# Score and maximum paired across the halves of TensorE's rows, three places for probabilities, and two copies moved

## What was changed

Maxima and scores are sent one by one: a score on one side stands beside a maximum on the other. In a half step the order is now score of side 0, maximum of side 1, PV, maximum of side 0, score of side 1; before, it was both maxima, both scores, PV. The probabilities have three places, and PV lags by up to two steps: the halves of a step's PV stand in the second half of the next step and in the first half of the one after. The undivided PV of a unit's first step stands where its second half would. The copy of o comes one step later. At the start, ScalarE's copy of `dn_y` stands ahead of the wait for the stored q, the loads of q and the copies of the ones.

```diff
--- before.py
+++ after.py
@@ -161,7 +161,7 @@
         qx = sb("qx", [P, NG, 2, QH], FP32R)
         kx = sb("kx", [P, NG, 2, N], FP32R)
         vst = sb("vst", [P, 2, KT, NG, HG, VW])
-        pr = sb("pr", [P, 4, 2, QH])
+        pr = sb("pr", [P, 6, 2, QH])
         mx = sb("mx", [P, 2, 2, 2 * QT, 2])
         negm = sb("negm", [P, 32])
         mt = sb("mt", [P, 32])
@@ -653,6 +653,8 @@
                 act.wait_ge(part2_ready if n == 1 else part1_ready, parts_of(1))
                 act.dma_start(q_dram[0, 0, :, :, n].rearrange("g s e j t -> (e j) (g s) t"),
                               qkp[:, 0, n % 2, 0:QH].bitcast(FP32)).then_inc(q_stored[0], 16)
+            act.wait_ge(setup_mm, 2)
+            nc.scalar.copy(dn_y[:, 1, :], ps[:, 4, :]).then_inc(setup_copied, 1)
             act.wait_ge(q_stored[0], QST)
             for side in range(2):
                 for rep in range(PARTS):
@@ -666,8 +668,6 @@
                 nc.scalar.copy(kx[rows, 1:NG, :, :].rearrange("p g j t -> p g (j t)"),
                                kx[rows, 0:1, :, :].rearrange("p g j t -> p g (j t)").bitcast(FP32)
                                .to_broadcast([ROWS - PROD, NG - 1, 2 * N])).then_inc(ones_copied, 1)
-            act.wait_ge(setup_mm, 2)
-            nc.scalar.copy(dn_y[:, 1, :], ps[:, 4, :]).then_inc(setup_copied, 1)
 
             def read_piece(n):
                 (kind, half), b = PIECES_OF_BATCH[n % NPIECES], n // NPIECES + 1
@@ -706,11 +706,11 @@
             for s in range(TOTAL):
                 for n in range(HG):
                     act.wait_ge(exp_scores, HG * s + n + 1)
-                    if n == 0 and s > 1:
-                        act.wait_ge(pv_done, s - 1)
-                    nc.scalar.activation(pr[:, 2 * (s % 2) + n // 2, n % 2, :],
+                    if n == 0 and s > 2:
+                        act.wait_ge(pv_done, s - 2)
+                    nc.scalar.activation(pr[:, 2 * (s % 3) + n // 2, n % 2, :],
                                          ps[:, SCORE_BANKS[scores.place("s", s, n)], :], ACT.Exp).then_inc(exp_done, 1)
-                    if n == 1 and s % STEPS == 0 and s > 0:
+                    if n == 1 and s % STEPS == 1 and s > 1:
                         copy_o(s // STEPS - 1)
                 if piece_at(s + LEAD) is not None:
                     read_piece(piece_at(s + LEAD))
@@ -1032,43 +1032,42 @@
                     by, count = before
                     pe.wait_ge({"max": max_read, "exp": exp_done, "piece": piece_read}[by], count)
 
-            def max_pair(c, k):
+            def max_side(c, k, side):
                 u, r = c // STEPS, c % STEPS
                 g, j, t = u % NG, r // QT, r % QT
-                if c == STEPS and k == 0:
-                    pe.wait_ge(ones_copied, 2)
-                    pe.wait_ge(zeros_ready, 4)
-                if r == 0 and k == 0:
-                    pe.wait_ge(q_loaded[g], LOAD * (u // NG + 1))
-                    if u // NG % 2 == 0:
-                        pe.wait_ge(k_loaded[g], LOAD * (u // (2 * NG) + 1))
-                place_read(maxima.before("max", c, k))
+                if side == 1:
+                    if c == STEPS and k == 0:
+                        pe.wait_ge(ones_copied, 2)
+                        pe.wait_ge(zeros_ready, 4)
+                    if r == 0 and k == 0:
+                        pe.wait_ge(q_loaded[g], LOAD * (u // NG + 1))
+                        if u // NG % 2 == 0:
+                            pe.wait_ge(k_loaded[g], LOAD * (u // (2 * NG) + 1))
+                    place_read(maxima.before("max", c, k))
                 banks = ps[:, MAX_BANKS[maxima.place("max", c, k)], :]
-                for side in range(2):
-                    nc.tensor.matmul(banks[:, side, :], side_rows(qx, SROWS, side)[:, g, j, t * P:(t + 1) * P],
-                                     side_rows(kx, SROWS, side)[:, g, j, k * 512:(k + 1) * 512],
-                                     start=True, stop=True).then_inc(max_scores, 1)
-
-            def score_pair(s, j):
+                nc.tensor.matmul(banks[:, side, :], side_rows(qx, SROWS, side)[:, g, j, t * P:(t + 1) * P],
+                                 side_rows(kx, SROWS, side)[:, g, j, k * 512:(k + 1) * 512],
+                                 start=True, stop=True).then_inc(max_scores, 1)
+
+            def score(s, n):
                 u, kt = s // STEPS, s % STEPS
-                g = u % NG
-                if kt == 0 and j == 0:
+                g, j, side = u % NG, n // 2, n % 2
+                if kt == 0 and n == 0:
                     pe.wait_ge(m_loaded[u % 2], MLOAD * (u // 2 + 1))
-                for side in range(2):
-                    place_read(scores.before("s", s, 2 * j + side))
-                for side in range(2):
-                    nc.tensor.matmul(ps[:, SCORE_BANKS[scores.place("s", s, 2 * j + side)], :],
-                                     side_rows(kx, ROWS, side)[:, g, j, kt * P:(kt + 1) * P],
-                                     side_rows(qx, ROWS, side)[:, g, j, :],
-                                     start=True, stop=True).then_inc(exp_scores, 1)
+                place_read(scores.before("s", s, n))
+                nc.tensor.matmul(ps[:, SCORE_BANKS[scores.place("s", s, n)], :],
+                                 side_rows(kx, ROWS, side)[:, g, j, kt * P:(kt + 1) * P],
+                                 side_rows(qx, ROWS, side)[:, g, j, :],
+                                 start=True, stop=True).then_inc(exp_scores, 1)
 
             def weigh_v(s, part):
+
                 u, kt = s // STEPS, s % STEPS
                 b, g = u // (2 * NG), u % NG
-                if kt == 0 and part == 1:
+                if s < 0 or (kt == 0 and part == 0):
                     return
                 t = slice(0, QH) if kt == 0 else slice(part * QH // 2, (part + 1) * QH // 2)
-                if part == 0:
+                if part == 0 or kt == 0:
                     pe.wait_ge(exp_done, HG * (s + 1))
                 if kt == 0:
                     pe.wait_ge(o_bank_free, u + 1)
@@ -1076,9 +1075,9 @@
                         pe.wait_ge(piece_split, splits_before(piece_of("v", b, 1) + 1))
                 for h in range(HG):
                     last = nc.tensor.matmul(ps[32 * h:32 * h + VW, 5, t], vst[:, b % 2, kt, g, h, :],
-                                            pr[:, 2 * (s % 2) + h // 2, h % 2, t],
+                                            pr[:, 2 * (s % 3) + h // 2, h % 2, t],
                                             start=(kt == 0), stop=(kt == STEPS - 1 and part == 1))
-                if kt == 0 or part == 1:
+                if part == 1:
                     last.then_inc(pv_done, 1)
 
             def make_piece(n):
@@ -1160,27 +1159,27 @@
                     project_out(n // 3 - 1)
 
             for c in range(LEAD):
-                max_pair(c, 0)
-                max_pair(c, 1)
+                for k in range(2):
+                    for side in (1, 0):
+                        max_side(c, k, side)
                 if piece_at(c) is not None:
                     make_piece(piece_at(c))
             for s in range(TOTAL):
-                if s + LEAD < TOTAL:
-                    max_pair(s + LEAD, 0)
-                score_pair(s, 0)
-                if s > 0:
-                    weigh_v(s - 1, 0)
-                if s + LEAD < TOTAL:
-                    max_pair(s + LEAD, 1)
-                score_pair(s, 1)
-                if s > 0:
-                    weigh_v(s - 1, 1)
+                for j in range(2):
+                    score(s, 2 * j)
+                    if s + LEAD < TOTAL:
+                        max_side(s + LEAD, j, 1)
+                    weigh_v(s - 2 + j, 1 - j)
+                    if s + LEAD < TOTAL:
+                        max_side(s + LEAD, j, 0)
+                    score(s, 2 * j + 1)
                 if s == TOTAL - 1:
                     project_out(2)
                     transpose_x1(0)
                 if piece_at(s + LEAD) is not None:
                     make_piece(piece_at(s + LEAD))
                 beside_attention(s - (TOTAL - 11))
+            weigh_v(TOTAL - 2, 1)
             weigh_v(TOTAL - 1, 0)
             weigh_v(TOTAL - 1, 1)
```

## What the kernel has to compute

```python
x = x + layernorm(attn(layernorm(x)))          # x: (4, 1024, 128)
x = x + layernorm(ffn(layernorm(x)))           # butterfly weights, exact gelu

def attn(x):                                   # H = 16 heads of d = 8
    q, k, v = split(x @ W_qkv + b_qkv)
    energy = einsum('bqhe,bkhe->bqhk', q, k)
    a = softmax(energy, axis=-1) / sqrt(128)
    return einsum('bihv,bvhd->bihd', a, v).reshape(B, N, E) @ W_out + b_out
```

## Where the time went without the edit

| what | us |
|---|---|
| median of 3 runs | 867.04 (866.89 to 867.27) |
| the profiled execution's own time | 866.02 |
| span of the profiled execution | 864.2 |
| PE busy, share | 771.4, 89% |
| DVE busy, share | 709.0, 82% |
| ACT busy, share | 655.2, 76% |
| POOL busy, share | 259.7, 30% |
| reductions of the maxima (L840), 512 | 622.3 busy, 91.2 idle before them, 80.9 of it released by L1048 |
| exponentials (L711), 1024 | 556.5 busy, 95.3 idle before them, 94.5 of it released by L1060 |
| loads of qx and of kx, issue to landing | 3.1 and 4.3 |

### Its profile

The page is one execution under the profiler, slowest core; times in us unless marked ns, Lnnn a source line. Parts: engine busy times, 40 slices in busy tenths (PEclk is TensorE's granted clock), DMA queues, the critical chain, the costliest instruction groups (busy, mean ns, idle before and its releaser), DMA issues.

```text
span 864.2 us, 17436 instructions
## 1 busy us (share of the span) xinstructions
PE 771.4 (89%) x6564; PEld 344.6 (40%) x6564; DVE 709.0 (82%) x954; ACT 655.2 (76%) x1201; POOL 259.7 (30%) x327
## 2 busy tenths in 40 slices
PE   4178999999999999999999999999999999899995
PEld 2033333333333343333333433333333333346874
DVE  6487899999998878999998789999999999456672
ACT  2504888888888878888888888888888888777674
POOL 5512433633333458443301210000000000023664
PEclk9557999999999999999999999999999999999999
DMA  7921111163231102453300002422200001010101
GB/s 195 157 61 35 37 43 44 43 189 67 44 67 44 44 20 91 138 138 86 52 23 15 13 13 69 115 44 43 44 19 19 20 19 34 8 39 31 46 25 49
DMA packets 35540, 49.33 MB, mean 57 GB/s; under 512 B 13955, under 2 KB 23428, under 8 KB 34438
## 3 DMA queue, kind: packets, MB, share of 16 engines
q1 hardware_dynamic: 31074, 37.07, 18.4%
q0 software_dynamic: 2592, 9.44, 3.3%
q10 hardware_dynamic: 1796, 1.76, 0.8%
HBM read 32.25 MB, written 15.99 MB: 56 GB/s over the span
## 4 chain that ended last, share of the span: by engine, by line
PE 83%; ACT 8%; issue 4%; DVE 4%; POOL 1%; DMA 1%; ACTq 0%; POOLq 0%; DVEq 0%
PE ps L1078 32%; PE ps L1048 22%; PE ps L1060 18%; ACT pr L711 5%; PE ps L1203 3%; PE ps L1197 2%; DVE mx L840 2%; PE ps L1099 2%; ACT kx L666 1%; PE ps L1004 1%; PE ps L1140 1%; PE ps L1009 1%; DMA q_parts<-qkp 1%; PE ps L1127 1%; POOL rs L593 0%
## 5 line engine op out<-in xcount | busy, mean ns | idle before, releaser
L840 DVE TENSOR_REDUCE mx<-ps 128x2 f32<-128x1024 f32 x512 | 622.3, 1224 | 91.2 <-PE ps L1048 80.9
L711 ACT ACTIVATE pr<-ps 128x512 f32<-128x512 f32 x1024 | 556.5, 595 | 95.3 <-PE ps L1060 94.5
L1078 PE MATMUL ps<-pr,vst 128*9 128x256 f32 (+1 forms) x3840 | 311.6, 396 | 0.0
L1048 PE MATMUL ps<-kx,qx 62*128 62x512 f32 x1024 | 259.2, 505 | 28.1 <-ACT dn_y L670 19.0
L1060 PE MATMUL ps<-qx,kx 64*128 64x512 f32 x1024 | 225.2, 424 | 44.8 <-ACT pr L711 44.7
L1048 PEld LDWEIGHTS ps<-kx,qx 62*128 62x128 f32 x1024 | 98.0, 189 | 253.9 <-issue 206.0
L1060 PEld LDWEIGHTS ps<-qx,kx 64*128 64x128 f32 x1024 | 109.2, 184 | 95.0 <-ACT pr L711 73.8
L551 POOL CAST mparts<-mt 128x32 fp32r<-128x32 f32 x32 | 6.7, 211 | 415.9 <-DVE mt L855 415.9
L1078 PEld LDWEIGHTS ps<-pr,vst 128*9 128x9 f32 x3840 | 57.0, 88 | 118.5 <-issue 62.3
L692 ACT COPY osb<-ps 128x512 f32<-128x512 f32 x32 | 18.8, 586 | 24.4 <-PE ps L1078 24.4
L1203 PE MATMUL ps<-wdn,wst 128*128 128x128 f32 x256 | 32.6, 278 | 0.8 <-ACT wst L729 0.8
(11 more groups left out here) (102 smaller groups left out, 393.9 us busy)
## 6 DMA issues: line engine op xcount, KB each, us to landing
kx<-k_parts SPq DMA_DIRECT2D x64, 128.0 KB, 4.3
qx<-q_parts SPq DMA_DIRECT2D x124, 64.0 KB, 3.1
q_parts<-qkp SPq DMA_DIRECT2D x21, 256.0 KB, 5.4
wst<-L_ffn_up_weights POOLq DMA_DIRECT2D x9, 512.0 KB, 4.3
wst<-L_ffn_down_weights POOLq DMA_DIRECT2D x9, 512.0 KB, 4.1
k_parts<-qkp SPq DMA_DIRECT2D x8, 512.0 KB, 4.9
o_sums<-osb SPq DMA_DIRECT2D x128, 18.0 KB
o_in<-o_sums SPq DMA_DIRECT2D x16, 144.0 KB
```

The source lines that it names most:

```text
L711: nc.scalar.activation(pr[:, 2 * (s % 2) + n // 2, n % 2, :], ps[:, SCORE_BANKS[scores.place("s", s, n)], :], ACT.Exp).then_inc(exp_done, 1)
L840: nc.vector.tensor_reduce(mx[:, c // STEPS % 2, :, c % STEPS, k], ps[:, MAX_BANKS[maxima.place("max", c, k)], :], AX.X, ALU.max).then_inc( ...
L1048: nc.tensor.matmul(banks[:, side, :], side_rows(qx, SROWS, side)[:, g, j, t * P:(t + 1) * P], side_rows(kx, SROWS, side)[:, g, j, k * 512: ...
L1078: last = nc.tensor.matmul(ps[32 * h:32 * h + VW, 5, t], vst[:, b % 2, kt, g, h, :], pr[:, 2 * (s % 2) + h // 2, h % 2, t], start=(kt == 0) ...
```

## Timing with the edit

Run time went up by 4.2%.

| kernel | median us | lowest to highest | ratio to before, 95% interval |
|---|---|---|---|
| before | 867.01 | 866.89 to 867.27 | 1 |
| changed | 903.43 | 902.79 to 905.11 | 1.0423 (1.0405 to 1.0441) |

The change made the kernel slower by 36.4 us. The profiled execution of the changed kernel took 902.9 us by its own time and spans 901.1 us; that of before spans 864.2 us, so the two traces differ by 36.9 us and can stand for the times.

A forecast was written before the change was run, and what follows sets the result against it. The prediction took TensorE and VectorE as nearly level in attention, with little slack on VectorE. Start minus 8, unit ends minus 32, steady cycle plus 41 and tail minus 4 gave minus 3: 864 us, from 840 to 886.

The forecast's parts named there:

- The mechanism: Steady cycle: PV between one reduction's two maxima makes a half step 1.335 us instead of 1.25, plus 41 us.
- The start: Start of attention: with dn_y copied ahead of the ones, maxima start at 30.1 instead of 38.35, minus 8 us.
- The unit ends: End of each unit: copying o a step later cuts VectorE's 1.55 us starvation to about 0.5, minus 32 us.
- The tail: Last 13 steps, without maxima: single scores with three places for probabilities save about 4 us.
- The way to the other side: Steady cycle: the chain through PV costs 0.04 us more a half step, plus 19 us, ending at 883 us.

## Afterwards

### Why the prediction was wrong

The main cause of the slower time is where PV stands: the change put it between the two maxima that one reduction reads. (Maxima are the products that VectorE reduces, PV is the product of the probabilities with v, and a half step is two maxima for one reduction, two scores and half of a PV; 16 of them are a unit.) These maxima have only two places. A reduction must end before the first maximum for its place may start; then TensorE has PV next in its program, and only then the second maximum, and only then can the next reduction of that place start. That loop measured 2.79 us for two half steps, 1.395 each, against 1.243 us before. Moving PV behind the half step's last score, with nothing else altered, took the time from 903.43 to 820.17 us.

- **The mechanism was foreseen, its size was not.** The prediction put the loop at 2.67 us, 1.335 us a half step, plus 41 us in all. It measured 1.395 us, and over 486 half steps (1.395 - 1.243) x 486 is plus 74 us. This is the step that failed. Nearly all of it is one term: from the load of the first maximum to PV the prediction had 0.32 us; it measured 0.42 us. In the trace of the kernel before, the first weights of a pair of scores load 0.45 us ahead of PV; 0.32 would put the second load 0.13 us behind the first, for which the prediction had no row. The two loads of a pair take 0.21 us together where one alone takes 0.18: the second starts about 0.03 us after the first, which gives 0.42. The other terms held: 1.28 us from reduction to load as read, 0.55 through PV as read, 0.54 from the second maximum to the reduction where 0.52 was read. An error of 0.12 us in the loop is counted 243 times, 29 us; the rest of the difference is that the old cycle was 1.243 us and not 1.25.
- **The start was overrated.** Copying `dn_y` ahead of the 10.64 us of ones was to let the maxima start 8 us earlier. It gave 2.3 us (38.35 to 36.09). The prediction took 3.1 us for a load of q to land, the median of the whole run. These four loads took 5.5 to 8.8 us: between 20 and 40 us, 3.49 MB are on their way at 174 GB/s, against 55 GB/s over the span, and by their packets the 16 DMA engines are full (share 1.01). The trace of the kernel before already had the same loads at 5.8 to 8.8 us. The stage has its own price, and the page's median is not it.
- **The unit ends came out as said, in part by luck.** Minus 32 us was forecast, from a hole of 1.55 us in VectorE's work shrinking to 0.5. The hole is 0.5 us now, the copy of o waits 0.9 us in all instead of 24.4, and 31 times 1.0 us is minus 31 us. But with the new order alone and the copy of o where it was, the hole was already down to about 1.0 us beyond the usual idle time, and that copy waited 0.18 us a unit instead of 0.77. So part of the gain came with the slower cycle and not with the later copy. In the fast cycle, with the old order and the rest of the change kept, the hole went from 1.54 to 0.72 us.
- **The tail brought less.** Minus 4 us was forecast for the steps without maxima; behind the last unit's row maximum the trace is 0.8 us shorter.
- **The sum.** Forecast were minus 8, minus 32, plus 41, minus 4, which is 864 us. Measured are about minus 2, minus 31, plus 74 and minus 1, plus 40, where the traces differ by 36.9. The 3 us left over are the error of these estimates: most units without pieces of the next batch's projections grew by 1.34 us (21.47 to 22.81) and not by 1.4, and three in a row with pieces by 2.8 us together (71.36 to 74.12). In the forecast gains of 44 us and a loss of 41 cancelled, so its sign hung on about 0.01 us in the loop (3 us over 243 loops). The way to the other side that the prediction named, a chain through PV 0.04 us longer a half step, is what happened, at 0.06 us.
- **Was it the loop, or TensorE?** With the order of TensorE's work unchanged and a quarter of each reduction left out (0.27 us shorter), the loop fell by 0.26 us to 2.53 and the time to 842.64 us. With scores and maxima still alternating over the halves but PV outside, the cycle was 1.21 to 1.22 us. And in the changed kernel itself TensorE took 1.23 us for the half step in which it waited for nothing, 1.56 for the one in which it waited for VectorE. The clock granted to TensorE was 1.00 of full speed, its level of 2.4 GHz, in both kernels from 200 to 300 us. So neither the pairing nor TensorE's own work set the pace of the changed kernel.
- **The rest of the change is good.** With the order inside a half step put back, and three places for probabilities, the later PV and the two moved copies kept, the kernel took 827.89 us, 39 us less than before. With the new order alone it took 958.69 us; there PV also waits 0.19 us in each loop for an exponential.

What stays open: no run took the third place, the later PV and the later copy of o one by one, so the 39 us are not divided among them. And with the later PV the cycle fell not only back to 1.243 but to 1.21 to 1.22 us. Before, ScalarE paused 0.16 us after each pair of exponentials and the scores' weights (L1060) loaded 0.24 us after the maxima's (L1048):

```profile
404.55 1.09 ACT L711 ACTIVATE pr<-ps 128x512 f32<-128x512 f32 x2 [0.16 <-PE ps L1060]
...
405.02 0.19 PEld L1048 LDWEIGHTS ps<-kx,qx 62*128 62x128 f32 x2 [0.43 <-issue]
...
405.26 0.22 PEld L1060 LDWEIGHTS ps<-qx,kx 64*128 64x128 f32 x2
```

With the order put back and the later PV kept, they (now L1058) load 0.11 us after:

```profile
546.94 0.19 PEld L1048 LDWEIGHTS ps<-kx,qx 62*128 62x128 f32 x2 [0.43 <-issue]
...
547.05 0.28 PEld L1058 LDWEIGHTS ps<-qx,kx 64*128 64x128 f32 x2
```

That fits scores that had been waiting for a bank to be read, but no run took that wait away by itself.

The Trainium skill, "TensorEngine Tiling (Array Packing)", section "Tiling Modes", says that a change of the tiling mode drains TensorE. The trace fits it in kind: loads for the two halves of the rows follow each other within 0.11 us, while PV, which spans all rows, loads 0.42 us after a maximum. No run here measured the drain by itself.

### What to carry to other kernels

When two products share one consumer, look at what the producing engine has in its program between them: all of it enters the loop from consumer back to producer, and with two places for the products one such loop is two turns. It sets the pace as soon as it is longer than two turns of each engine by itself: here it took 2.79 us, where TensorE needed 2 x 1.23. Write the loop down link by link, with a row for each; an error of 0.1 us in it is multiplied by the number of loops, 243 here. Idle time on the consumer does not free it from the chain: shortening the reduction by 0.27 us here gave 0.26 us back in each loop. And read the price of a wait in the stage where it stands, not from the median of the run.

### What the runs showed of the hardware

A reduction of 128x1024 from PSUM is recorded with 1.224 us, but eight in a row took 9.14 us, so they can repeat every (9.14 - 1.22)/7 = 1.13 us. The Trainium skill, "Perfetto Trace Analysis", section "Optimizing Scalar/DVE Operations", says that the recorded time is longer than the busy one because the write acknowledgement overlaps with the next instruction; the trace agrees, with 0.09 us. With 768 elements instead of 1024 the record is 0.958 us, which is 0.266 us for 256 elements, 1.04 ns each. At that rate, as an estimate, 0.16 us of the record and 0.07 us of the repeat do not grow with the elements; that section has about 0.125 us a busy VectorE instruction on PSUM, which the 0.07 here does not bear out. A load of 64 KB took 3.1 us in the median of the run, but four of them took 5.5 to 8.8 us at the start, where the stores and loads of k and q run at once.
